# Two mixture-of-experts layers in one kernel: the weights are split expert by expert, and most of them beside the routed tiles

**Profile.** How to read it: one execution, slowest core, us unless ns; L and a number is a source line. 1 busy time by engine, 2 the same in 40 slices (tenths; PEclk the granted TensorE clock), 3 DMA queues, 4 the chain that set the end, 5 groups by cost and what they waited for, 6 DMA issues and landing times. The chain is left out here.

```text
span 2101.0 us, 49216 instructions
## 1 busy us (share of the span) xinstructions
PE 1860.2 (89%) x14556; PEld 1577.0 (75%) x14557; DVE 1187.5 (57%) x2863; ACT 837.1 (40%) x1757; POOL 757.0 (36%) x1292
## 2 busy tenths in 40 slices
PE   5999995739999999999985899999559979999997
PEld 4888884638888888888874677777447767888886
DVE  4787885963333333333335788888566674444443
ACT  3766675512222222222223666666432242222222
POOL 4877773013333232323221232332233322333333
PEclk9999998569999999999997999999779999999999
DMA  6511110201111111111114711111112213333332
GB/s 217 182 45 37 45 38 27 81 13 29 27 28 27 27 27 27 27 27 27 27 21 138 240 63 53 60 63 54 46 41 73 73 55 53 52 55 54 51 55 38
DMA packets 116454, 122.09 MB, mean 58 GB/s; under 512 B 21568, under 2 KB 105536, under 8 KB 116384
## 3 DMA queue, kind: packets, MB, share of 16 engines
q1 hardware_dynamic: 90224, 85.85, 13.0%
q0 software_dynamic: 26160, 35.34, 10.2%
HBM read 64.12 MB, written 48.63 MB: 54 GB/s over the span
## 5 line engine op out<-in xcount | busy, mean ns | idle before, releaser
L56 DVE TENSOR_TENSOR f0r_hT_low<-bank,f0r_hT_high 128x512 fp32r<-128x512 f32 x134 | 92.7, 691 | 335.5 <-ACT f0r_hT_high L1514 335.5
L1504 ACT ACTIVATE f0r_sg<-bank 128x512 f32<-128x512 f32 x134 | 80.0, 597 | 473.1 <-PE bank L1431 473.1
L723 ACT COPY a_weightsT<-bank 128x512 f32<-128x512 f32 x256 | 148.1, 592 | 110.5 <-PE bank L889 107.5
L1431 PE MATMUL bank<-high,f0r_xT_high 128*128 x536 | 180.6, 418 | 8.2 <-issue 7.4
L1431 PE MATMUL bank<-low,f0r_xT_high 128*128 x536 | 167.7, 394 | 0.0
L1431 PE MATMUL bank<-high,f0r_xT_low 128*128 x536 | 166.9, 392 | 0.0
L718 ACT ACTIVATE a_scores<-a_scores 128x512 f32<-128x512 f32 x256 | 160.9, 641 | 9.9 <-POOL a_scores L384 9.7
L889 PE MATMUL bank<-ident,a_scores 128*128 128x128 f32 x1024 | 155.4, 280 | 0.7 <-ACT a_kT L707 0.4
L384 POOL TENSOR_TENSOR a_scores<-a_scores,a_mx 128x512 f32<-128x512 f32 x128 | 131.7, 1039 | 46.6 <-DVE a_mx L505 46.6
L1504 ACT ACTIVATE f1r_sg<-bank 128x512 f32<-128x512 f32 x71 | 42.5, 599 | 251.2 <-PE bank L1431 251.2
L889 PEld LDWEIGHTS bank<-ident,a_scores 128*128 128x128 f32 x1024 | 116.3, 144 | 24.0 <-issue 20.4
(11 more groups left out here) (275 smaller groups left out, 4761.7 us busy)
## 6 DMA issues: line engine op xcount, KB each, us to landing
f1r_xin<-slots_in SPq DMA_DIRECT2D x71, 128.0 KB, 2.1
slots_in<-a_zeros SPq DMA_DIRECT2D x32, 258.0 KB, 2.7
a_ctxT<-ctx SPq DMA_DIRECT2D x64, 128.0 KB, 2.1
raw<-L_ffn_w SPq DMA_DIRECT2D x2, 4096.0 KB, 15.5
X<-a_xw SPq DMA_DIRECT2D x64, 128.0 KB, 2.0
sums<-a_xw SPq DMA_DIRECT2D x32, 128.0 KB, 1.9
raw_down<-L_ffn_w SPq DMA_DIRECT2D x1, 4096.0 KB, 19.4
rows<-r_rows SPq DMA_DIRECT2D x32, 128.0 KB, 1.7
```

What stands on the lines that cost most here:

```text
L56: return dve.tensor_tensor(out, whole, high.bitcast(F32), ALU.subtract)
L723: act.copy(PTs[:, j % 2, :], PT[j % 2][:]).then_inc(pt_copied, 1)
L1431: last = pe.matmul(out, lhs(a, c), w(b, c), start=start and number == 0 and c == 0, stop=stop and number == 2 and c == chunks - 1)
L1504: act.activation(sg[:, r, :], Gb[r][:], ACT.Silu).then_inc(silu_done, 1)
```

**Timings so far.**

| | before |
|---|---|
| time, median of 3 runs | 2097.14 us (2094.9 to 2097.69) |
| the profiled execution: its time, its span | 2102.69 us, 2101.0 us |
| TensorE matmul busy | 1860.2 us, 89% of the span |
| VectorE busy | 1187.5 us, 57% |
| ScalarE busy | 837.1 us, 40% |
| GpSimd busy | 757.0 us, 36% |
| mean granted TensorE clock | 0.945 |

**Computes.**

```python
def _L0_ffn_ref(x, router_w, router_b, w1, w3, w2):
    logits = xf @ router_w + router_b
    probs = jax.nn.softmax(logits, axis=-1)
    top_p, top_i = jax.lax.top_k(probs, K)
    top_p = top_p / jnp.sum(top_p, axis=-1, keepdims=True)
    gates = jnp.zeros((T, e), xf.dtype).at[jnp.arange(T)[:, None], top_i].add(top_p)
    h = jax.nn.silu(jnp.einsum('td,edf->etf', xf, w1)) * jnp.einsum('td,edf->etf', xf, w3)
    expert_out = jnp.einsum('etf,efd->etd', h, w2)
    out = jnp.einsum('te,etd->td', gates, expert_out)
...
def _L1_ffn_ref(x, ln_scale, ln_bias, gate_w, Wg, Wu, Wd, sWg, sWu, sWd):
...
    out = _swiglu(xf, sWg, sWu, sWd)
    for e in range(NUM_EXPERTS):
        out = out + w[:, e:e + 1] * _swiglu(xf, Wg[e], Wu[e], Wd[e])
```

**Modification.** The splitting is ordered by expert. In the router of layer 0, VectorE makes only the low parts of expert 0 (6 of 24 pieces); the other 18 it makes behind its own work of the routed tiles 0 to 3, in lots of 5, 5, 4 and 4. In layer 1 the shared expert's split weights move to pieces 5 to 7 and 13 to 15, so that the experts 0 to 4 are split by the end of the shared phase; the seven pieces of experts 5 to 7 are split by ScalarE and VectorE behind their work of the routed tiles 0 to 2. In every routed tile TensorE waits ahead of its first product for the count that its own expert needs, a value computed from the register with the expert's number. The loop that splits beside the shared expert becomes two loops.

```diff
@@ -90,9 +90,18 @@
 
     def shared(self, part, which):
 
-        first = 2 * self.size // PIECE - 6
+        first = self.size // PIECE * (1 if part is None else part) + 5
         return (self.raw_high if part is None else self.high)[:].rearrange("p w s -> p (w s)")[
-            :, bass.ds((first + 3 * (1 if part is None else part) + which) * PIECE, PIECE)]
+            :, bass.ds((first + which) * PIECE, PIECE)]
+
+    def late_pieces(self, layer):
+
+        if layer == 0:
+            of = lambda e: [(False, 2 * e), (False, 2 * e + 1), (False, 8 + 2 * e), (False, 8 + 2 * e + 1),
+                            (True, 2 * e), (True, 2 * e + 1)]
+            return [[(*piece, piece == of(e)[-1]) for piece in of(e)] for e in range(4)]
+        return [[(False, 5, False), (False, 13, True)], [(False, 6, False), (False, 14, True)],
+                [(False, 7, False), (False, 15, False), (True, 7, True)]]
 
     def twins(self, one, other, shape, stack):
 
@@ -1090,8 +1099,7 @@
             hot_row, hot_tile = sb("hot_row", [P, 4, P]), sb("hot_tile", [P, 4, 2, moe.tiles])
             shift_by, rows = sb("shift_by", [P, 2, nt]), sb("rows", [P, 4, D])
             found, found_id = core.bank[4], sb("found_id", [P, moe.tiles])
-            hot_ready, hot_used, shift_ready, down_high = (
-                sem(s) for s in ("hot_ready", "hot_used", "shift_ready", "down_high"))
+            hot_ready, hot_used, shift_ready = (sem(s) for s in ("hot_ready", "hot_used", "shift_ready"))
             rows_ready, rows_kept = sem("rows_ready"), [sem(f"rows_kept{r}") for r in range(4)]
 
         consts, to_exp, expd, counted, prefix, chain = (sem(s) for s in ("consts", "to_exp", "expd", "counted", "prefix", "chain"))
@@ -1172,7 +1180,7 @@
                 for which in range(3):
                     act.copy(core.shared(0, which), core.shared(None, which)).then_inc(shared_high, 1)
             act.wait_ge(core.experts_loaded, 48 * (moe.layer + 1))
-            for k in range(10 if second else 16):
+            for k in (0, 1, 2, 3, 4, 8, 9, 10, 11, 12) if second else range(16):
                 high, low, raw = core.pieces(False)(k)
                 act.copy(high, raw).then_inc(core.high_ready[moe.layer], 1)
             if not second:
@@ -1185,7 +1193,7 @@
                 act.wait_ge(rows_ready, nt)
                 for k in range(8):
                     high, low, raw = core.pieces(True)(k)
-                    act.copy(high, raw).then_inc(down_high, 1)
+                    act.copy(high, raw).then_inc(core.down_high, 1)
 
         @block.vector
         def _(dve):
@@ -1296,14 +1304,12 @@
             link(tt(found_id[:], found_id[:], cmp_tile[:, 0:n, 0], ALU.add))
             link(dve.tensor_scalar(found_id[:], found_id[:], -1.0, None, ALU.add))
             link(dve.tensor_copy(st["place"][:], found_id[:]))
-            for k in range(16):
-                high, low, raw = core.pieces(False)(k)
-                dve.wait_ge(core.high_ready[0], k + 1)
-                rest(dve, low, raw, high)
-            for k in range(8):
-                high, low, raw = core.pieces(True)(k)
-                dve.wait_ge(down_high, k + 1)
-                rest(dve, low, raw, high)
+            dve.wait_ge(core.high_ready[0], 16)
+            dve.wait_ge(core.down_high, 8)
+            for down, k, last_of_expert in core.late_pieces(0)[0]:
+                high, low, raw = core.pieces(down)(k)
+                made_low = rest(dve, low, raw, high)
+            made_low.then_inc(core.low_done[0], 8)
 
 
 def scatter(moe, st, pool, rows, ready, sent):
@@ -1360,7 +1366,9 @@
         Gb, Ub, HTb = core.bank[0:2], core.bank[2:4], core.bank[4:6]
         Yb, XTb = core.bank[6], core.bank[7]
 
+        late = core.late_pieces(moe.layer)
         if routed:
+            late_high = sem("late_high")
             turns, gathering, x_in, meta_loaded = sem("turns"), sem("gathering"), [sem("x_in0"), sem("x_in1")], sem("meta_loaded")
             added = core.scattered[4 + 2 * moe.layer:6 + 2 * moe.layer]
         else:
@@ -1437,6 +1445,8 @@
 
             def gate(i, p, u, e):
                 k, r = i * U + u, ring(p, u)
+                if routed and u == 0:
+                    pe.wait_ge(core.low_done[moe.layer], e * 8 + 8)
                 wait(pe, silu_done, k - 1)
                 product(Gb[r][:], of_x(p), weight(0, u, e), KC, True, True, (
                     (0, 0, xt_high, i + 1), (0, 1, None, 0), (1, 0, xt_split, i + 1))).then_inc(g_done, 1)
@@ -1532,15 +1542,17 @@
                 act.wait_ge(y_ready, rows)
                 act.copy(high, raw).then_inc(last_high, 1)
 
+            def body_and_highs(i, p):
+                body(i, p)
+                if moe.layer == 1 and isinstance(i, int) and i < len(late):
+                    for down, k, last_of_expert in late[i]:
+                        high, low, raw = core.pieces(down)(k)
+                        act.copy(high, raw).then_inc(late_high, 1)
+
             if routed:
-                over_tiles(act, n, body)
+                over_tiles(act, n, body_and_highs)
             else:
                 over_shared(act, n, body, lambda k: None, lambda k: down_high(k, 4 * k + 4))
-                for k in range(10, 16):
-                    high, low, raw = core.pieces(False)(k)
-                    act.wait_ge(d_done, n)
-                    act.copy(high, raw).then_inc(last_high, 1)
-                down_high(7, n)
 
         @block.vector
         def _(dve):
@@ -1622,16 +1634,34 @@
 
                 high, low, raw = core.pieces(down)(k)
                 dve.wait_ge(sem, count)
-                rest(dve, low, raw, high)
+                return rest(dve, low, raw, high)
+
+            def low_down(k):
+                made = low(True, k, last_high, k + 1)
+                if isinstance(k, int) and k == 6:
+                    made.then_inc(core.low_done[1], 40)
+
+            def body_and_lows(i, p):
+                body(i, p)
+                if not isinstance(i, int) or not 0 <= i < 4:
+                    return
+                if moe.layer == 1:
+                    lows = late[i] if i < len(late) else []
+                    made = sum(len(pieces) for pieces in late[:i])
+                else:
+                    lows = [piece for pieces in late[1:] for piece in pieces][(0, 5, 10, 14)[i]:(5, 10, 14, 18)[i]]
+                for at, (down, k, last_of_expert) in enumerate(lows):
+                    if moe.layer == 1:
+                        made_low = low(down, k, late_high, made + at + 1)
+                    else:
+                        made_low = low(down, k, core.down_high, 8)
+                    if last_of_expert:
+                        made_low.then_inc(core.low_done[moe.layer], 8)
 
             if routed:
-                over_tiles(dve, n, body)
+                over_tiles(dve, n, body_and_lows)
             else:
-                over_shared(dve, n, body, lambda k: low(False, k, core.high_ready[1], 10),
-                            lambda k: low(True, k, last_high, k + 1))
-                for k in range(10, 16):
-                    low(False, k, last_high, k - 2)
-                low(True, 7, last_high, 14)
+                over_shared(dve, n, body, lambda k: low(False, k, core.high_ready[1], 10), low_down)
 
         @block.gpsimd
         def _(pool):
@@ -1677,10 +1707,11 @@
 
     for i in range(4):
         body(i, i % 2)
-    with eng.Fori(2, 12) as turn:
-        for p in (0, 1):
-            body(2 * turn + p, p)
-        gate_up(turn - 2)
+    for turns, first in ((2, 0), (7, 8)):
+        with eng.Fori(turns, turns + 5) as turn:
+            for p in (0, 1):
+                body(2 * turn + p, p)
+            gate_up(turn + (first - turns))
     with eng.Fori(12, n // 2 - 1) as turn:
         for p in (0, 1):
             body(2 * turn + p, p)
@@ -1734,6 +1765,7 @@
         core.zeroed = [core.sem(f"slots_zeroed{m.layer}") for m in moes]
         core.x_loaded = [core.sem("x_first_loaded"), core.sem("x_second_loaded"), core.sem("x_rest_loaded")]
         core.experts_loaded = core.sem("experts_loaded")
+        core.low_done, core.down_high = [core.sem("low_done0"), core.sem("low_done1")], core.sem("down_high")
         core.high_ready = [core.sem("high_ready0"), core.sem("high_ready1")]
         core.scattered = [core.sem(f"scattered{i}") for i in range(10)]
         core.bank = [stack.enter_context(nc.psum_tensor(f"bank{b}", [P, BANK], F32)) for b in range(8)]
```

**Predicted.** The prediction took splitting ahead of both routed phases as what holds TensorE, with VectorE the bound in layer 0. Sum: 2097.1 - 16.0 (layer 0) - 4.6 (layer 1) + 2.5 (waits) = 2079 us, range 2070 to 2090 us.

**Outcome.** The edit saved 0.87% of the run time.

The kernel takes 2078.07 us after the change (median, 2077.72 to 2079.75), against 2096.48 us before: 18.4 us less, a ratio of 0.9913 with a 95% interval of 0.99 to 0.9926.

A forecast was written before the change was run, and what follows sets the result against it.

The forecast's parts named there:

- The gain at layer 0's entry: Entry of layer 0's routed phase: 18 low parts of 1.145 us leave VectorE's path ahead of TensorE, 20.6 us less.
- What the lots give back in layer 0: Layer 0's first routed tiles: a lot of five costs some 1.7 us, a lot of four 0.6 us, 4.6 us in all.
- Layer 1's entry: Entry of layer 1's routed phase: the last result's write of about 2.1 us would end the phase, 6.6 us less.
- the 2 us forecast to be given back in the first tiles: Layer 1's tiles 0 to 2: the pieces split beside them give back about 2 us.
- The computed waits: One wait in each of 67 + 71 routed tiles, partly hidden by TensorE's sequencer: 2.5 us for all 138, an estimate.
- the other side of the forecast: Every routed tile: register arithmetic and wait not hidden, 0.23 us each, 32 us, kernel about 2109 us; slower had chance 0.07.

**Why the prediction was right.**

Forecast were 2079 us with a range of 2070 to 2090 us; the kernel took 2078.07 us, 18.4 us less than the 2096.48 us of before. The main cause is the shorter standstill of TensorE at the entry of layer 0's routed tiles: 14.48 us instead of 34.97 us, since 18 of the 24 subtractions on VectorE no longer stand ahead of it. With layer 0's part of the change alone the kernel took 2083.51 us against 2097.41 us of before in the same comparison, 13.9 us less.

- **The gain at layer 0's entry** was reckoned as 18 pieces of 1.145 us, 20.6 us; the standstill became 20.5 us shorter. The step held because every other engine had ended the phase before VectorE did, so that the phase's end moved by the whole of what VectorE lost. When the routed phase gave them work again before the change, GpSimd had been idle for 91.60 us, ScalarE for 52.95 us and TensorE for 34.97 us, but VectorE for 1.84 us only (1.79 us after the change, so that it still ends the phase):

```profile
448.03 0.21 DVE L1592 COPY f0r_from_index<-m_place 128x1 int32<-128x1 int32 x2 [1.84 <-PEq L113]
448.34 0.19 POOL L1647 TENSOR_TENSOR f0r_turn_taken<-eps 128x1 f32<-128x1 f32 x1 [91.60 <-DVE f0r_from_index L1592]
...
452.97 0.37 ACT L1509 CAST f0r_xT_high<-bank 128x256 fp32r<-128x256 f32 x1 [52.95 <-PE bank L1413]
```

- **What the lots give back in layer 0** was reckoned from VectorE's slack: from the end of its last multiply in a tile to TensorE's need of the low part of the hidden values. The forecast was 1.7 us for a lot of five pieces, 0.6 us for four, 4.6 us in all; tiles 1 to 4 became 1.8, 1.8, 0.6 and 0.6 us longer, 4.8 us. With the lots split between a tile's two units, all else as in the change, these tiles returned to 9.32 to 9.48 us and the kernel took 2073.37 us. So the loss is one of order in VectorE's queue: the average of VectorE's load (57% of the span) says nothing of it, since in those tiles it was the wait that ended last.
- **Layer 1's entry** was forecast at 6.6 us less, since the write of the last shared result would end the phase in place of the last low part; the standstill went from 12.97 to 6.22 us, 6.75 us less, and TensorE started 5.8 us behind that result, where the forecast had 5.9 us. Of the 2 us forecast to be given back in the first tiles, one tile gave back 0.6 us. The first tile lasted 1.0 us longer, for which the sum had no term; it is not put down to the change, since it took still longer, 4.57 us against 4.29 us, in a kernel whose layer 1 was that of before. That these two misses nearly cancel is luck. With layer 1's part alone the kernel took 2093.56 us against 2097.41 us, 3.9 us less than before.
- **The computed waits** were given 2.5 us as an allowance for 138 tiles. With the waits alone added to the kernel before, it took 2100.03 us against 2097.41 us, 2.6 us more (1.5 to 5.2 by the interval). The allowance was an estimate without a sum behind it, so that its size came right by luck in part, and the place was not said. Nothing is paid inside a turn of six tiles, where the beat in layer 0 remains 9.32 or 9.40 us; each of the eleven readings of the experts' numbers costs 0.1 us more in layer 0. In layer 1 a reading took 0.06 to 0.17 us more than in the two kernels without waits there, which differ by 0.07 us themselves. So the other side of the forecast, that each tile pays 0.23 us, 32 us in all, is excluded. Which instruction at the reading takes the added tenth was not tried. The Trainium skill, "TensorE: Matmul & The Clock Gate", section "Architectural detail: the array is 16× 32×32, not 1× 128×128", gives TensorE an engine queue of 64 instructions. A count computed while earlier products still wait in such a queue would cost nothing; the unchanged beat agrees with that, though no row here shows the queue itself.
- **A rival that fell**: that part of the gain lies outside the entries, as the 3.4 us by which layer 1's attention was shorter in the trace. With layer 0's part alone the attention was even 5.1 us shorter in the trace, and yet the kernel gained 13.9 us (10.5 to 16.1), not the 19.6 us that entry, tiles, readings and attention would make together. Layer 0's part (13.9 us) and layer 1's part (3.9 us) account for 17.8 of 18.4 us. With the waits alone, where no splitting was moved, the attention lasted 405.0 us. It lasted longest in the two executions that lay furthest above their kernel's median: 409.0 us in the kernel before (6.2 us above) and 408.5 us with layer 1's part alone (2.3 us above). These two kernels are also the only ones without waits in layer 0; that the waits have no part in the attention's length was not tried by itself.

**What to carry to other kernels.**

Work that prepared data for later use, but stood ahead of a phase, cost its full length here, because every other engine had ended before it. Moved beside the phase it costs only what exceeds the slack of the engine that takes it, and that slack is read from one row pair: when the engine ends its last work of a step, and when the other engine wants its next result. Lots cut to that slack (here at most three pieces of 1.145 us at a time) cost nothing, while lots of five cost 1.8 us each. A wait for a computed count in every tile was cheap here, 2.6 us for 138 tiles; measure it alone, because its price may appear at another place of the loop.

**What the runs showed of the hardware.**

The subtractions that split weights read two operands from SBUF, and GpSimd was held up beside them. GpSimd in layer 1 before and after the change, at tile 0's result, with its indirect DMA:

```profile
1748.64 0.19 POOL L1657 TENSOR_TENSOR f1r_turn_taken<-eps 128x1 f32<-128x1 f32 x1 [33.37 <-DVE f1r_index L1587]
1748.98 1.64 POOL L1658 DMA_INDIRECT out<-f1r_y,f1r_index  x1 [0.15 <-issue]
```

```profile
1724.55 1.10 POOL L1687 TENSOR_TENSOR f1r_turn_taken<-eps 128x1 f32<-128x1 f32 x1 [27.74 <-DVE f1r_index L1599]
1725.80 2.44 POOL L1688 DMA_INDIRECT out<-f1r_y,f1r_index  x1 [0.15 <-issue]
```

A one-column addition took 1.10 instead of 0.19 us and the indirect DMA's instruction 2.44 instead of 1.64 us; VectorE split two pieces from 1724.38 to 1726.73 us. The addition ended at 1725.65 us, just behind the first of the two subtractions, which ended at 1725.60 us. ScalarE was rounding weights too, from 1725.99 us on, but it is not the cause: with layer 0's lots split between a tile's units the same two instructions took 1.10 and 2.45 us behind tile 0 of layer 0, where ScalarE rounds no weights, and the addition ended again just behind VectorE's subtraction (449.08 against 449.03 us). The Trainium skill, "GPSIMD Engine Reference", section "1. Specifications", says that GpSimd's SBUF interfaces are shared with VectorE and contended by its instructions with two SBUF inputs; the trace agrees. It cost nothing here: no wait of TensorE, VectorE or ScalarE in these tiles is put down to GpSimd.

The first products of layer 1's routed phase ran at a granted clock of 0.50 (1.2 GHz) after a standstill of either length, and how long they did so scattered. Windows of 2 us, before and after (width, busy time of the engines, then the granted clock, the share of the DMA engines, GB/s):

```profile
1740.00:1742.00 2.00, 2.00 (x8) 1.60 (x7) 0.01 (x1) 0.86 (x2) 0.00 (x0) 0.62 0.48 5
1742.00:1744.00 2.00, 2.00 (x11) 1.60 (x10) 1.11 (x2) 0.00 (x0) 0.00 (x0) 1.00 0.46 120
```

```profile
1713.00:1715.00 2.00, 2.00 (x6) 1.52 (x6) 0.00 (x0) 0.00 (x0) 0.00 (x0) 0.50 1.53 28
1715.00:1717.00 2.00, 2.00 (x7) 1.60 (x6) 0.42 (x1) 1.34 (x3) 0.00 (x0) 0.50 0.42 4
```

Before, TensorE began at 1736.54 us and had the full clock (2.4 GHz) from 1742 us on; after, it began at 1711.35 us and was still at 0.50 until 1717 us. From the first silu to the second it took 3.30 us before, 3.07 us with the waits alone and 4.57 us with layer 0's part alone, all three behind 13 us of standstill; behind 6.2 us it took 4.29 us with the whole change, 4.21 us with layer 1's part alone and 4.32 us with the split lots. A shorter standstill saved no slow products here. The spread of 1.5 us is not put down to the change, since the kernels with the long standstill alone show it.
